# Side operations over four graphs, statistics moved, and a strided write in place of a strided read

**Trace summary.** One profiled execution on the slowest core, in us unless ns is written; L12 is line 12 of the kernel. 1 busy time (PEld: TensorE's weight loads), 2 busy tenths in 40 slices (PEclk: granted clock), 3 DMA queues, 4 the chain that ended last, 5 costly groups with the idle time before them and its releaser, 6 DMA issues.

```text
span 328.5 us, 6328 instructions
## 1 busy us (share of the span) xinstructions
PE 291.2 (89%) x2110; PEld 279.9 (85%) x2110; DVE 275.7 (84%) x713; ACT 232.3 (71%) x457; POOL 25.6 (8%) x34
## 2 busy tenths in 40 slices
PE   7977687979886999889997999889997999999991
PEld 6776676979886999889996999889996999999990
DVE  6799999986997787898888887898798888895565
ACT  1675799895479658697579858696669858868242
POOL 4400300200030000300002000300012000000000
PEclk9999999988999899999999999999999999999997
DMA  6990088090085200941057300931067210011002
GB/s 217 225 204 20 1 203 182 26 224 10 0 184 126 78 2 2 222 128 36 1 122 164 101 2 14 230 111 35 0 142 152 62 32 3 0 34 32 2 2 63
DMA packets 28835, 27.87 MB, mean 85 GB/s; under 512 B 2538, under 2 KB 20468, under 8 KB 28676
## 3 DMA queue, kind: packets, MB, share of 16 engines
q1 hardware_dynamic: 27848, 27.01, 35.3%
q10 hardware_dynamic: 860, 0.40, 0.4%
q0 software_dynamic: 96, 0.07, 0.4%
HBM read 23.27 MB, written 4.19 MB: 84 GB/s over the span
## 4 chain that ended last, share of the span: by engine, by line
PE 49%; DVE 19%; issue 17%; ACT 10%; POOL 3%; DVEq 0%; ACTq 0%; POOLq 0%
PE banks L1204 9%; PE banks L1206 8%; PE banks L1205 8%; PE banks L1338 6%; PE banks L1340 5%; PE banks L1339 5%; ACT x_norm L441 3%; PE banks L1288 3%; DVE stats L735 3%; DVE adj_T L840 3%; ACT conv_hi L540 2%; DVE edge_m L846 2%; PE banks L1259 1%; DVE place L901 1%; POOL rstd L377 1%
## 5 line engine op out<-in xcount | busy, mean ns | idle before, releaser
L1204 PE MATMUL banks<-a_hi,w_hi 128*128 128x248 f32 (+2 forms) x328 | 93.8, 286 | 7.6 <-DVE w_lo L954 3.6
L1205 PE MATMUL banks<-a_lo,w_hi 128*128 128x248 f32 (+2 forms) x328 | 91.7, 280 | 0.0
L1206 PE MATMUL banks<-a_hi,w_lo 128*128 128x248 f32 (+2 forms) x328 | 91.7, 280 | 0.0
L1204 PEld LDWEIGHTS banks<-a_hi,w_hi 128*128 128x128 f32 x328 | 62.6, 191 | 9.6 <-issue 6.8
L1205 PEld LDWEIGHTS banks<-a_lo,w_hi 128*128 128x128 f32 x328 | 62.7, 191 | 0.5
L1206 PEld LDWEIGHTS banks<-a_hi,w_lo 128*128 128x128 f32 x328 | 62.6, 191 | 0.0
L565 ACT ACTIVATE banks<-gate_bias 128x512 f32<-128x512 f32 x64 | 35.2, 598 | 2.9 <-DVE place L907 2.8
L377 POOL TENSOR_TENSOR rstd<-var_eps,halves 128x8 f32<-128x8 f32 (+1 forms) x9 | 14.1, 1566 | 218.0 <-DVE var_eps L752 218.0
L540 ACT ACTIVATE conv_hi<-place 128x512 fp32r<-128x512 f32 x16 | 17.3, 1126 | 18.8 <-DVE place L889 18.8
L1338 PE MATMUL banks<-w_hi,h_hi 128*128 128x384 f32 x64 | 22.6, 354 | 8.5 <-ACT banks L565 8.5
L490 ACT ACTIVATE a_f<-banks,bn_shift,bn_scale 128x512 f32<-128x512 f32 x16 | 12.5, 784 | 22.8 <-PE banks L1206 22.0
(11 more groups left out here) (154 smaller groups left out, 719.1 us busy)
## 6 DMA issues: line engine op xcount, KB each, us to landing
adj_in<-in_adj SPq DMA_DIRECT2D x64, 256.0 KB, 6.0
place<-in_x SPq DMA_DIRECT2D x32, 64.0 KB, 2.4
out<-x_slot SPq DMA_DIRECT2D x32, 64.0 KB
out<-place SPq DMA_DIRECT2D x30, 64.0 KB
x_slot<-in_x SPq DMA_DIRECT2D x28, 64.0 KB, 2.3
place<-in_L_gnn_conv_w SPq DMA_DIRECT2D x1, 1088.0 KB, 6.1
place<-in_L_gnn_w_ih SPq DMA_DIRECT2D x1, 384.0 KB, 7.8
x_slot<-in_x ACTq DMA_DIRECT2D x4, 64.0 KB, 2.5
```

The lines of the kernel that those rows point to most:

```text
L1204: pe.matmul(out, w_hi[:, mat, :], hi, start=start, stop=False)
L1205: pe.matmul(out, w_hi[:, mat, :], lo, start=False, stop=False)
L1206: final = pe.matmul(out, w_lo[:, mat, :], hi, start=False, stop=stop)
```

**Starting point.**

| what | before |
|---|---|
| time, median of 3 runs | 328.85 us |
| the profiled execution: its time, its span | 330.44 us, 328.5 us |
| TensorE matmul busy | 291.2 us (89%) |
| VectorE busy | 275.7 us (84%) |
| ScalarE busy | 232.3 us (71%) |
| TensorE busy in 217 to 254 us, 254 to 291 us | 34.32 us, 36.99 us |
| VectorE busy in 217 to 254 us, 254 to 291 us | 32.20 us, 32.28 us |
| conv_high (L540), 128x512, x16 | 1126 ns each |
| conv_low (L895), 128x512, x16 | 1084 ns each |
| z_times_h (L919), 128x256, x31 | 417 ns each |
| residual (L873), two operands in SBUF, 128x512, x16 | 687 ns each |
| h_hi copy (L477) by ScalarE, 128x512, one | 0.59 us |

**Reference program.**

```python
h = jnp.maximum(_layernorm(x, axis=-1), 0.0)            # x: 64 graphs x 128 nodes x 128
xc = jnp.transpose(h, (0, 2, 1))                         # per graph: channels x nodes
c = relu(bn1(conv1d(xc, conv1_w)))                       # 1 tap
x_conv = relu(bn2(conv1d(c, conv2_w, pad=8)) + xc)       # 17 taps
s = h @ w_se.T + b_se
A = exp(-squared_distances(s)) * adj
x_nmp = A @ relu(h @ w_msg.T + b_msg)
gi = concat([x_conv, x_nmp]) @ w_ih.T + b_ih
gh = h @ w_hh.T + b_hh
r = sigmoid(gi_r + gh_r); z = sigmoid(gi_z + gh_z)
n = tanh(gi_n + r * gh_n)
out = x + (1 - z) * n + z * h
```

**Change tried.**

- z_side and n_side, and the tanh of n (gate_n), run over four graphs instead of two; the second four of stage s wait until the next iteration, behind its h_low. In the last stage the second four are split into two, one and one.
- x_stats moves from behind parity_part(s, 1) to the place before conv_out(s, 0, ...); x_moments moves behind conv_out(s, 1, ...).
- The second stage gets the order of the later ones on VectorE and TensorE, and the end of the first stage is reordered.
- conv_high and conv_low read conv_f in its own order (node outer, graph inner) and write conv_hi and conv_lo with a stride; before, they read with a stride and wrote contiguously.
- On ScalarE h_flat comes behind gate_n, h_nodes(s, 0) behind g_scaled, message_relu between the two conv1_out.

```diff
-        def before_unit(s, u):
-
-            return unit_count(s, u - 2) if u < 4 else unit_count(s, 1)
+        SIDES = [slice(0, 4), slice(4, 8)]
+        LAST_SIDES = [slice(0, 4), slice(4, 6), slice(6, 7), slice(7, 8)]
+
+        def sides(s):
+            return LAST_SIDES if s == NP - 1 else SIDES
+
+        def side_count(s, i):
+            return len(SIDES) * s + i + 1
+
+        def side_units(s, i):
+
+            return unit_count(s, (1, 3)[i] if s < NP - 1 else i + 1)
+
+        def side_before(s, u):
+
+            return side_count(s, 0) if u > 1 else side_count(s - 1, 1)
+
+        def side_slots(s, i):
+            graphs = sides(s)[i]
+            first = graphs.start % GB
+            return slice(first, first + graphs.stop - graphs.start)
...
             def conv_high(s, k):
                 act.wait_ge(convf_ready, 4 * s + 3 + k)
-                act.activation(conv_hi[:, half(k)].rearrange("p (b n) -> p b n", b=GB), by_graph(conv_f[:, half(k)]), ACT.Relu
+                act.activation(by_node(conv_hi[:, half(k)]), conv_f[:, half(k)].rearrange("p (n b) -> p n b", b=GB), ACT.Relu
                                ).then_inc(convhi_ready, 1)
...
             def gates_rz(s, u):
                 act.wait_ge(gru_done, unit_count(s, u))
-                wait(act, zn_ready, before_unit(s, u))
+                wait(act, zn_ready, side_before(s, u))
                 act.activation(t_rz[:, slots(s, u), :], gate_cols(s, u, RZ_COL, HN_COL), ACT.Tanh, scale=0.5
                                ).then_inc(rz_ready, 1)
 
-            def gate_n(s, u):
-                act.wait_ge(npre_ready, unit_count(s, u))
-                act.activation(n_buf[:, slots(s, u), :], n_buf[:, slots(s, u), :], ACT.Tanh).then_inc(ngate_ready, 1)
+            def gate_n(s, i):
+                act.wait_ge(npre_ready, side_units(s, i))
+                rows = n_buf[:, side_slots(s, i), :]
+                act.activation(rows, rows, ACT.Tanh).then_inc(ngate_ready, 1)
...
                     gates_rz(s - 1, 3)
                     if ahead:
-                        h_copies(t, 0)
-                        h_copies(t, 1)
-                gate_n(s - 1, 3)
+                        h_columns(t, 0)
+                        h_columns(t, 1)
+                gate_n(s - 1, 1)
+                if s > 1 and ahead:
+                    h_flat(t, 0)
+                    h_flat(t, 1)
                 g_scaled(s)
+                h_nodes(s, 0)
                 if ahead:
                     conv1_out(t, 0)
+                    message_relu(t)
                     conv1_out(t, 1)
-                    message_relu(t)
                     dist_sides_out(t)
                     edges(t, 0)
                     edges(t, 1)
@@ -672,16 +691,12 @@
                 if not ahead:
                     gate_seed(s, GB)
                     gate_seed(s, GB + 1)
-                h_nodes(s, 0)
-                if s > 1:
-                    h_nodes(s, 1)
+                h_nodes(s, 1)
                 conv_high(s, 0)
                 conv_high(s, 1)
                 if ahead:
                     a1_high_sums(t)
                     a1_high_phases(t)
-                if s == 1:
-                    h_nodes(s, 1)
                 if s + 2 < NP:
                     x_normed(s + 2, 0)
                 gates_rz(s, 0)
...
             def conv_low(s, k):
                 dve.wait_ge(convhi_ready, 2 * s + k + 1)
-                low, high = (ap[:, half(k)].rearrange("p (b n) -> p b n", b=GB) for ap in (conv_lo, conv_hi))
-                dve.scalar_tensor_tensor(low, by_graph(conv_f[:, half(k)]), 0.0, high.bitcast(F32), ALU.max, ALU.subtract
+                low, high = (by_node(ap[:, half(k)]) for ap in (conv_lo, conv_hi))
+                flat = conv_f[:, half(k)].rearrange("p (n b) -> p n b", b=GB)
+                dve.scalar_tensor_tensor(low, flat, 0.0, high.bitcast(F32), ALU.max, ALU.subtract
                                          ).then_inc(convlo_ready, 1)
...
-            def z_times_h(s, u):
-                graphs = units(s)[u]
-                dve.wait_ge(rz_ready, unit_count(s, u))
+            def z_times_h(s, i):
+                graphs = sides(s)[i]
+                dve.wait_ge(rz_ready, side_units(s, i))
                 dve.wait_ge(nodes_ready, PB * s + graphs.stop)
                 rows = h_rows[:, graphs, :]
-                dve.scalar_tensor_tensor(rows, t_rz[:, slots(s, u), D:2 * D], 1.0, rows, ALU.add, ALU.mult
+                dve.scalar_tensor_tensor(rows, t_rz[:, side_slots(s, i), D:2 * D], 1.0, rows, ALU.add, ALU.mult
...
                 nmp_low(0, 0)
                 nmp_low(0, 1)
+                conv_low(0, 0)
                 messages(1)
-                conv_low(0, 0)
                 conv_low(0, 1)
                 dist_sides(1)
                 n_gate_in(0, 0)
-                phase_sums(1)
-                z_side(0, 0)
                 x_stats(2, 0)
                 x_stats(2, 1)
                 x_moments(3, 3 * PB, slice(0, PB))
                 n_gate_in(0, 1)
-                n_side(0, 0)
+                phase_sums(1)
                 adj_transposed(1, 0)
                 adj_transposed(1, 1)
-                z_side(0, 1)
                 masked_edges(1, 0)
                 masked_edges(1, 1)
-                n_side(0, 1)
                 a1_low_sums(1)
-                n_gate_in(0, 2)
                 nmp_low(1, 0)
                 nmp_low(1, 1)
-                z_side(0, 2)
-                n_side(0, 2)
-
-            def gates(s):
-                n_gate_in(s, 0)
-                n_gate_in(s, 1)
-                z_side(s, 0)
-                z_side(s, 1)
...
             def iteration(s):
                 t = s + 1
@@ -1145,8 +1111,10 @@
                 if ahead:
                     h_low(t, 0)
                     h_low(t, 1)
-                z_side(s - 1, 3)
-                n_side(s - 1, 3)
+                z_side(s - 1, 1)
+                n_side(s - 1, 1)
+                if s == 1:
+                    a1_low_phases(s)
                 if ahead:
                     messages(t)
                     dist_sides(t)
@@ -1156,6 +1124,9 @@
                 if ahead:
                     phase_sums(t)
                 parity_part(s, 0)
+                if s + 2 < NP:
+                    x_stats(s + 2, 0)
+                    x_stats(s + 2, 1)
                 conv_out(s, 0, 0)
                 conv_out(s, 0, 1)
                 if ahead:
@@ -1164,39 +1135,37 @@
                     masked_edges(t, 0)
                     masked_edges(t, 1)
                 parity_part(s, 1)
-                if s + 2 < NP:
-                    x_stats(s + 2, 0)
-                    x_stats(s + 2, 1)
-                    x_moments(s + 3, PB * (s + 3), slice(0, PB))
                 conv_out(s, 1, 0)
                 conv_out(s, 1, 1)
+                if s + 2 < NP:
+                    x_moments(s + 3, PB * (s + 3), slice(0, PB))
                 conv_low(s, 0)
                 conv_low(s, 1)
                 if ahead:
                     a1_low_sums(t)
                     a1_low_phases(t)
-                gates(s)
+                n_gate_in(s, 0)
+                n_gate_in(s, 1)
+                z_side(s, 0)
                 if ahead:
                     nmp_low(t, 0)
                 n_side(s, 0)
                 if ahead:
                     nmp_low(t, 1)
-                n_side(s, 1)
                 n_gate_in(s, 2)
-                z_side(s, 2)
-                n_side(s, 2)
 
             first_pair()
-            second_pair()
-            for s in range(2, NP):
+            for s in range(1, NP):
                 iteration(s)
             last = NP - 1
+            z_side(last, 1)
             n_gate_in(last, 3)
+            n_side(last, 1)
+            z_side(last, 2)
+            n_gate_in(last, 4)
             z_side(last, 3)
-            n_gate_in(last, 4)
-            z_side(last, 4)
+            n_side(last, 2)
             n_side(last, 3)
-            n_side(last, 4)
 
...
                 conv2_product(s, "a0", 0, 2)
-                if ahead and s > 1:
+                if ahead:
                     dist_transposes(t)
                 conv2_product(s, "a0", 2)
                 conv2_product(s, "a1", 0, 3)
-                if ahead and s > 1:
+                if ahead:
                     distances(t, 0)
                     distances(t, 1)
                     mark_written(t)
                 conv2_product(s, "a1", 3)
-                if s == 1:
-                    dist_transposes(t)
                 conv2_product(s, "b")
-                if s == 1:
-                    distances(t, 0)
-                    distances(t, 1)
-                    mark_written(t)
```

More of the change, by code:

```diff
@@ L345, in iteration @@
                     for b in range(PB):
-                        sp.wait_ge(y_ready, unit_count(s - 1, b // 2))
+                        sp.wait_ge(y_ready, side_count(s - 1, b // GB))
                         store_y(s - 1, b)
@@ L356, in _ @@
```

(88 more changed lines are left out.)

**Outcome.** Change in run time: -3.1%.

The changed kernel takes 319.62 us (median of 4, 317.95 to 320.52) against 329.75 us for the kernel before beside it: a ratio of 0.969, 95% interval 0.9632 to 0.9748, about 10 us less. The spans of the two profiled executions differ by 328.5 - 317.6 = 10.9 us. Executions of the kernel before take 328.3 to 329.0 us at a mean granted clock of 0.988 to 0.990, or 330.0 to 330.7 us at 0.983 to 0.985; the profiled one is of the longer kind.

The account below looks back on a forecast made before the run. The prediction took TensorE as the bound, held up by VectorE's list at the GRU. About 9 us from full iterations, 4 from the second stage and 1 from the first sum to 14 us; it predicted 315.5 us, range 311 to 321 us.

Parts of the forecast that it names:

- TensorE bounds the kernel and VectorE holds it up at the GRU: At the GRU, VectorE's list makes TensorE wait, in all 8.5 us for bias seeds and 6.2 us for conv_low.
- 2.5 us of statistics and moments can be hidden in VectorE's idle times: Between parity_part and conv_out: about 2.5 us leaves the path, hidden where VectorE idles 1.70 us (product a1) and 0.80 us (conv_high).
- The feared delay from the longer z and n sides: Iteration head: about 1.1 us more before messages; strongest counter-case: conv_out of a1 2.7 us late, b0 waits, near 334 us.
- each full iteration wins 2.2 us: Four full iterations: hiding statistics and moments, with conv_out of a1 a little late for b0, gains 2.2 us each, about 9 us.
- The 2.67 us: Most that hiding statistics and moments frees in each of four full iterations, 10.7 us in all; periods 36.64 against 33.97 us.
- the first two stages give 5 us together: Second stage, waiting longest (2.9 and 1.2 us), loses its slower order: about 4 us; end of first stage: about 1 us.
- the strided write adds nothing: Conv_high and conv_low: the strided write may halve neither 1.1 us instruction, and its gain is slack, so nothing is added.

**Why the direction was right and the gain was a third too large.**

**The main cause.** The kernel got faster because the statistics and moments of a later stage left VectorE's path from the last convolution product to the GRU. With these moved alone, on the kernel before, the time fell from 329.0 to 323.06 us and the period of an iteration from 36.64 to 35.20 us; with these alone put back in the changed kernel the time was 328.2 us, the period 36.58 us, and TensorE waited again about 1 us for conv_low in each of five iterations. The merged sides, the new order and the strided write without it bring 0.8 us by the medians, 1.7 us by the means. On top of it they bring more: between the kernel with the statistics moved alone and the changed one the spans differ by 322.1 - 317.6 = 4.5 us, of which 2.35 us lie ahead of the second stage's first GRU matmul (105.15 against 102.80 us) and 1.40 us in the interval behind it (36.73 against 35.33 us).

**That TensorE bounds the kernel and VectorE holds it up at the GRU: right.** TensorE's busy time hardly changed (291.2 to 289.7 us); its waits for conv_low went from 6.2 us to none.

**That 2.5 us of statistics and moments can be hidden in VectorE's idle times: right for VectorE.** In the changed kernel conv_out follows the statistics without a gap and TensorE does not wait for it. The feared delay from the longer z and n sides at the head of the iteration, which would have made product b0 wait, did not show: in the iterations 2 to 5 TensorE waits for the seeds only.

**That each full iteration wins 2.2 us (2.67 us, by which the one iteration without statistics was shorter, less about 0.5 us for the longer sides): this is the step that failed.** It won 1.31 us in three iterations (36.64 to 35.33 us) and 2.14 us in the fourth (34.50 us). The wait for the bias seeds, 1.40 us before (2.93 us in the second stage) and absent in the iteration without statistics, stayed at 1.17 us in four of the five iterations with statistics. I had followed the moments on VectorE and not their consumer. The variance goes to GpSimd (a power that gives one over the deviation, then the norm bias), the norm bias to ScalarE's x_norm, and x_norm stands ahead of the gates that release the seeds. In the new place the power starts within 0.02 us of conv_low, and mostly loses: it takes 2.60 us in the four iterations in which it is 3 to 5 ns ahead and 1.64 us in the one in which it is 13 ns ahead, and the seeds are waited for 1.17 against 0.34 us. That this one iteration had its gain is luck. Before the change conv_out ran in between, and the power took 1.64 us. A kernel in which one small VectorE instruction was exchanged had both cases in one execution: three iterations at 1.64 us with waits of 0.21 to 0.38 us, two at 2.60 us with 1.16 us. With the moments between the two conv_out the power took 1.64 us in all five, the wait was at most 0.64 us, and the kernel took 318.26 us, which is too near 319.62 us to be told apart by the intervals; so the cause of the wait is shown in the traces, its full price in time is not. The 2.67 us were perhaps too much from the start: the iteration without statistics lacks ScalarE's x_norm (1.65 us) as well, which stands ahead of the gates and which the change leaves there; what this costs was not tested. The Trainium skill (SBUF — State Buffer, section Who interferes with whom) says that a VectorE instruction with two operands in SBUF and a GpSimd instruction that reads SBUF exclude each other, and that the one issued first holds for its whole length. The trace agrees in one direction: conv_low has two such operands and is 1.1 us long, and the power loses 2.60 - 1.64 = 0.96 us to it. In the other direction it does not: beside a power that had begun 13 ns earlier the pair of conv_low took 2.17 us, and 2.14 us where the power lost; beside one that had begun 0.37 us earlier, in the kernel with the moments between and the strided read, a conv_low took 1.08 us. Here the measurement decides.

**That the first two stages give 5 us together: right in size, by other terms.** At the first GRU matmul of the second stage the changed kernel is 105.79 - 102.80 = 2.99 us ahead, and the interval behind it shrank from 38.18 to 35.33 us. In the chain of the kernel before these two matmuls stand at

```profile
105.79 0.44 PE banks L1338
...
143.97 0.44 PE banks L1338
```

Against the usual 36.64 us that is 1.54 us that I had not counted: the wait of 2.93 us there had been followed by 3.2 us at a granted clock of 0.58, and behind the wait of 1.17 us the clock is 1.00. This is read from one execution, whose mean granted clock was 0.984. By an estimate such a stretch lowers the mean by 0.42 x 3.2 / 328.5 = 0.004, so executions of the kernel before at 0.989 probably lack it. On the other side the second stage got two new waits of TensorE, 1.55 us for x_norm before the messages and 1.39 us for common_part, where it had waited 0.60 and 0.67 us around the distances. They come with the merged sides and the new order and not with the statistics: with the statistics put back they were there (1.6 and 2.6 us), with the statistics moved alone they were not. ScalarE waits 2.9 us at the end of the first stage for the n side over four graphs, as the gates of the next graphs reuse its rows.

**That the strided write adds nothing: right for the instructions, doubtful for the kernel.** Conv_high takes 1141 ns (1126 before), conv_low 1115 ns (1084), and with the statistics put back, where no power runs beside conv_low, 1124 and 1089 ns. Yet with the strided read put back the kernel took 322.3 us, as GpSimd was then held off in every iteration (2.52 and 1.22 us). There conv_low starts 0 to 12 ns ahead of the power in every iteration, with the strided write 3 to 13 ns behind it: a difference of nanoseconds, and so luck. With the power out of conv_low's way, strided read and strided write gave 319.64 and 318.26 us, whose intervals overlap.

Summed up: the time fell by 10.1 us, where 315.5 us meant 13.4 us (the terms add up to 14 us, which would have been 314.9 us). The four full iterations were to give 8.8 us and gave 3 x 1.31 + 2.14 = 6.1 us, and in the three of 1.31 us the seeds were waited for 0.83 us longer than in the fourth. The first two stages were to give 5 us and gave 2.99 + 1.54 = 4.5 us. Together that is 10.6 of the 10.9 us by which the spans of the two profiled executions differ.

**What to carry to other kernels.**

When work is moved into an idle time of one engine, follow its result to the last engine that uses it, and look at what will run beside each step of that chain; an engine that is busy 9% of the time can hold the path. Here a short instruction on GpSimd had to start clearly ahead of a long VectorE instruction with two operands in SBUF, not beside it: 0.38 us was enough, 2 to 5 ns was not. What a removed wait is worth can be read beforehand from an iteration in which its cause is absent, but only as a bound, and only after a look at what else that iteration lacks.

**What the runs showed of the hardware.**

- GpSimd's power over 128x8 took 1.64 us. Started within 0.02 us of VectorE's conv_low it took 2.60 us where it was 2 to 5 ns ahead (6 times) and 1.64 us where it was 7 to 19 ns ahead (4 times), both within one execution; where conv_low was 0 to 12 ns ahead it took 2.51 to 2.54 us (10 times).
- The norm bias over 128x8 took 0.20 us alone in the first stage and 0.97 us beside a_lo of VectorE, which has two operands in SBUF: it ended at 205.04 us, a_lo at 204.97 us.
- The reverse did not happen: beside a power that had begun 13 ns earlier the pair of conv_low took 2.17 us, against 2.14 us where the power lost; beside one that had begun 0.37 us earlier a conv_low took 1.08 us.
- A stride of 512 bytes on the write side cost about the same as one of 16 bytes on the read side: 1141 and 1126 ns for ScalarE over 128x512. For VectorE it was 1115 and 1084 ns, where the form with the strided write also reads its second operand with that stride; VectorE's instructions over 128x512 without a stride took 684 ns.
- A wait of TensorE of 2.93 us was followed by 3.2 us at a granted clock of 0.58; the wait of 1.17 us in the same place was followed by 1.00. In another place of the second stage a wait of 2.62 us was followed by 0.60 in one kernel and a wait of 2.63 us by 1.00 in another.
